# Router logits and layer 1 values from one product per token tile, and mask products of two experts on separate row groups, in a two-layer attention and mixture-of-experts kernel

## The edit

The router's weights and the value weights lie side by side in `small` as two blocks of 68 columns, each 64 value columns and 4 router columns. One product of 136 columns per token tile takes the place of z1 and v1. Two tiles share a bank, so the job has two banks, `zv 0` and `zv 1`, claimed together where z1 was claimed. Both are given back by the fourth ScalarE copy of the values, and the claim of v1 is gone. VectorE adds the router's bias in two instructions and ScalarE copies the values in four, at the place in its list where it made two copies.

The mask product of an expert reads 32 rows (0 to 31, or 64 to 95) in place of 128. For the experts 1 and 2, and 3 and 4, the two mask products are issued one behind the other on the two row groups, each into its expert's bank, ahead of both hidden products; the others are issued singly. `gmT` gets the mask in rows 0 to 7 and 64 to 71 from one instruction over 72 rows.

```diff
+ZV = P + NE
-    "z1_made": 1, "route1": 8, ... "v1_made": 1, "v1_copied": 2,
+    "zv_made": 2, "route1": 9, ... "v1_copied": 4,
 # the plan of the banks
-        add(b, "z1", "route1", 1)
+        for pair in range(2):
+            add(b, ("zv", pair), "v1_copied", 4)
         for j in range(4):
             add(b, ("rope", j), "rope", (1, 2, 4, 5)[j])
             if j == 2:
-                add(b, "pick", "route1", 7)
-        add(b, "v1", "v1_copied", 2)
+                add(b, "pick", "route1", 8)
         if more:
             q_jobs(b + 1, 0, range(Q_THIRD, HH))
         add(b, ("hidden", 0), "gelu_made", 1)
...
+        def zv_parts(b, pair):
+            return bank(b, ("zv", pair))[:, 0:2 * ZV].rearrange("p (n c) -> p n c", n=4)
-        gm = gmT[0:NE, :]
+        gm = gmT[0:64 + NE, :]
 # TensorE
-                o = claim("z1")
+                zv = [claim(("zv", pair)) for pair in range(2)]
...
                 for t in range(NT):
-                    mm = pe.matmul(o[:, NE * t:NE * (t + 1)], xT[:, P * t:P * (t + 1)], wgate, start=True, stop=True)
-                mm.then_inc(sem["z1_made"], 1)
+                    mm = pe.matmul(zv[t // 2][:, ZV * (t % 2):ZV * (t % 2 + 1)], xT[:, P * t:P * (t + 1)], wzv, start=True, stop=True,
+                                   skip_group_check=True)
+                    if t % 2:
+                        mm.then_inc(sem["zv_made"], 1)
...
-                o = claim("v1")
-                for t in range(NT):
-                    mm = pe.matmul(o[:, P * t:P * (t + 1)], xT[:, P * t:P * (t + 1)], wv1, start=True, stop=True)
-                mm.then_inc(sem["v1_made"], 1)
                 if more:
                     queries(up_next, claim_next, 0, range(Q_THIRD, HH))
...
+                def masks(experts):
+                    for r, e in enumerate(experts):
+                        rows = slice(64 * r, 64 * r + 32)
+                        pe.matmul(claim(("hidden", e)), selw[rows, e, :], gmT[rows, :], start=True, stop=False, skip_group_check=True)

                 def hidden(e):
-                    o = claim(("hidden", e))
-                    pe.matmul(o, selw[:, e, :], gmT[:, :], start=True, stop=False, skip_group_check=True)
+                    o = bank(b, ("hidden", e))
                     three(o, [w[:, e, :] for w in w1], [m[:, :] for m in xTs], first=False).then_inc(sem["hidden_made"], 1)
                     if e:
                         down1(e - 1)
+                masks([0])
                 hidden(0)
...
-                for e in range(1, NE):
-                    if e not in EXPERT_AT.values():
+                dense = [e for e in range(1, NE) if e not in EXPERT_AT.values()]
+                for n in range(0, len(dense), 2):
+                    masks(dense[n:n + 2])
+                    for e in dense[n:n + 2]:
                         hidden(e)
 # ScalarE, behind cast_queries(range(6)) and round_part(0, 0, 0)
-                scalar.wait_ge(sem["v1_made"], up("v1_made", 1))
-                for k in range(2):
-                    scalar.activation(v1g[:, :, :, k, ...], bank(b, "v1")..., ACT.Copy).then_inc(sem["v1_copied"], 1)
+                scalar.wait_ge(sem["zv_made"], up("zv_made", 2))
+                scalar.wait_ge(sem["route1"], up("route1", 2))
+                for pair in range(2):
+                    for k in range(2):
+                        scalar.activation(v1g[:, 2 * pair:2 * pair + 2, :, k, ...], zv_parts(b, pair)[:, :, 0:P // 2]..., ACT.Copy).then_inc(sem["v1_copied"], 1)
 # VectorE
-                dve.wait_ge(sem["z1_made"], up("z1_made", 1))
-                step(up, "route1", dve.tensor_tensor(R[1], bank(b, "z1")[:, 0:NT * NE]..., bgw, ALU.add))
+                for pair in range(2):
+                    dve.wait_ge(sem["zv_made"], up("zv_made", pair + 1))
+                    dve.tensor_tensor(R[1][:, 2 * pair:2 * pair + 2, :]..., zv_parts(b, pair)[:, :, P // 2:ZV // 2]..., bgw, ALU.add).then_inc(sem["route1"], 1)
+                count["route1"] = 2
+                dve.wait_ge(sem["route1"], up("route1", 2))
...
-                step(up, "route1", dve.tensor_scalar(gm, ohT[0:NE, :], 1.0, -MASKED, ALU.subtract, ALU.mult))
+                step(up, "route1", dve.tensor_scalar(gm, ohT[0:64 + NE, :], 1.0, -MASKED, ALU.subtract, ALU.mult))
```

More of the change, by code:

```diff
@@ L78 @@
     "stats1": 4, "moments1": 4, "biased1": 1, "scales1": 1, "xn1_ready": 4, "x1T_made": 1, "x1T_copied": 1, "splits1": 2,
-    "z1_made": 1, "route1": 8, "pick_turned": 1, "rope_in": 4, "rope": 10, "rope_cast": 4,
+    "zv_made": 2, "route1": 9, "pick_turned": 1, "rope_in": 4, "rope": 10, "rope_cast": 4,
     "q_parts_stored": 48, "k_parts_stored": 48,
-    "parts_loaded0": 64, "parts_loaded1": 32, "parts_loaded2": 32, "v1_filled": 3, "v1_made": 1, "v1_copied": 2, "rough1_made": NMJ * NG, "max1": NMJ * NG,
+    "parts_loaded0": 64, "parts_loaded1": 32, "parts_loaded2": 32, "v1_filled": 3, "v1_copied": 4, "rough1_made": NMJ * NG, "max1": NMJ * NG,
     "max1_parts": 3 * NG, "maxT1_made": NG, "maxT1_copied": NG, "max1_stored0": 8 * NG, "max1_stored1": 8 * NG, "max1_rows0": 8 * NG, "max1_rows1": 8 * NG,
@@ L325, in build @@
         small = sb("small", [P, 3 * P + 8 + 8 + 8 + 8 + 4], F32)
-        wv1, wo1, ident = small[:, 0:P], small[:, P:2 * P], small[:, 2 * P:3 * P]
-        wr = small[:, 3 * P:3 * P + 8]
-        wgate = small[:, 3 * P + 8:3 * P + 16]
+        wzv, wo1, ident = small[:, 0:ZV], small[:, ZV:ZV + P], small[:, ZV + P:ZV + 2 * P]
+        wr = small[:, ZV + 2 * P:ZV + 2 * P + 8]
         bg = small[:, 3 * P + 16:3 * P + 24]
@@ L874, in _ @@
                     queries(up_next, claim_next, 0, range(Q_SECOND, Q_THIRD))
-                o = claim("z1")
+                zv = [claim(("zv", pair)) for pair in range(2)]
                 if not more:
-                    unread_products(o, 10)
+                    unread_products(zv[0], 10)
                 pe.wait_ge(sem["x1T_copied"], up("x1T_copied", 1))
                 for t in range(NT):
-                    mm = pe.matmul(o[:, NE * t:NE * (t + 1)], xT[:, P * t:P * (t + 1)], wgate, start=True, stop=True)
-                mm.then_inc(sem["z1_made"], 1)
+                    mm = pe.matmul(zv[t // 2][:, ZV * (t % 2):ZV * (t % 2 + 1)], xT[:, P * t:P * (t + 1)], wzv, start=True, stop=True,
+                                   skip_group_check=True)
+                    if t % 2:
+                        mm.then_inc(sem["zv_made"], 1)
                 pe.wait_ge(sem["splits1"], up("splits1", 2))
@@ L887, in _ @@
                         turn(claim("pick"), lambda t: picks[:, 3 * 32 * t:3 * 32 * t + P],
-                             lambda t: pe.wait_ge(sem["route1"], up("route1", 6)) if t == 0 else None, BF16).then_inc(sem["pick_turned"], 1)
-                o = claim("v1")
-                for t in range(NT):
-                    mm = pe.matmul(o[:, P * t:P * (t + 1)], xT[:, P * t:P * (t + 1)], wv1, start=True, stop=True)
-                mm.then_inc(sem["v1_made"], 1)
+                             lambda t: pe.wait_ge(sem["route1"], up("route1", 7)) if t == 0 else None, BF16).then_inc(sem["pick_turned"], 1)
                 if more:
                     queries(up_next, claim_next, 0, range(Q_THIRD, HH))
-                pe.wait_ge(sem["route1"], up("route1", 7))
+                pe.wait_ge(sem["route1"], up("route1", 8))
                 pe.wait_ge(sem["heads_added"], up("heads_added", 1))
@@ L900, in _ @@
                 add_product(ohT, b2p[:, :], True, False)
-                pe.wait_ge(sem["route1"], up("route1", 8))
+                pe.wait_ge(sem["route1"], up("route1", 9))
+                def masks(experts):
+                    for r, e in enumerate(experts):
+                        rows = slice(64 * r, 64 * r + 32)
+                        pe.matmul(claim(("hidden", e)), selw[rows, e, :], gmT[rows, :], start=True, stop=False, skip_group_check=True)
                 def hidden(e):
-                    o = claim(("hidden", e))
-                    pe.matmul(o, selw[:, e, :], gmT[:, :], start=True, stop=False, skip_group_check=True)
+                    o = bank(b, ("hidden", e))
                     three(o, [w[:, e, :] for w in w1], [m[:, :] for m in xTs], first=False).then_inc(sem["hidden_made"], 1)
@@ L954, in values_job @@
                     if g == 0 and i == 0:
-                        pe.wait_ge(sem["v1_copied"], up("v1_copied", 2))
+                        pe.wait_ge(sem["v1_copied"], up("v1_copied", 4))
                     o = bank(b, ("pv1", g // 2))
@@ L973, in _ @@
                     if slot in EXPERT_AT:
+                        masks([EXPERT_AT[slot]])
                         hidden(EXPERT_AT[slot])
@@ L1143, in _ @@
                 scalar.wait_ge(sem["v1_filled"], up("v1_filled", 3))
-                scalar.wait_ge(sem["v1_made"], up("v1_made", 1))
-                for k in range(2):
-                    scalar.activation(v1g[:, :, :, k, :, VO * k:VO * k + DH1].rearrange("p t g h d -> p (t g) h d"),
```

(25 more changed lines are left out.)

## What the kernel has to compute

```python
# layer 1, for each sequence; xn is the layer norm of x, 512 x 128
q, k, v = jnp.split(xn @ w_qkv, 3, axis=-1)          # 16 heads of width 8, rotary q and k
att = jax.nn.softmax(jnp.where(causal_mask, -jnp.inf, q @ k.T * scale))
attention = (att @ v) @ w_out

logits = xn @ Wg + bg                                # 8 experts
idx = jnp.argmax(jax.nn.softmax(logits), axis=-1)    # one expert per token
h = jax.nn.gelu(jnp.einsum('th,ehi->tei', xn, W1) + b1, approximate=False)
y = jnp.einsum('tei,eih->teh', h, W2) + b2
x = x + attention + jnp.take_along_axis(y, idx[:, None, None], axis=1)[:, 0, :]
```

## The kernel as it stood

| | |
|---|---|
| time, median of 3 runs | 1132.27 us (1131.09 to 1133.28) |
| profiled execution: its time, its span | 1132.61 us, 1130.5 us |
| granted TensorE clock, mean | 0.995 of full speed |
| TensorE matmul busy | 1072.6 us, 95% |
| VectorE, ScalarE, GpSimd busy | 793.7 us (70%), 559.3 us (49%), 245.2 us (22%) |
| chain of work that ended last, by engine | PE 65%, DVE 13%, ACT 4%, DMA 4%, issue 3% |

### One profiled run, no edit

The page is one execution under the profiler, slowest core; times in us unless marked ns, Lnnn a source line. Parts: engine busy times, 40 slices in busy tenths (PEclk is TensorE's granted clock), DMA queues, the critical chain, the costliest instruction groups (busy, mean ns, idle before and its releaser), DMA issues.

```text
span 1130.5 us, 34936 instructions
## 1 busy us (share of the span) xinstructions
PE 1072.6 (95%) x14754; PEld 769.3 (68%) x14754; DVE 793.7 (70%) x1992; ACT 559.3 (49%) x1033; POOL 245.2 (22%) x537
## 2 busy tenths in 40 slices
PE   7899999999999999999999999999999999999998
PEld 6677747786477864778558775678746777477863
DVE  7778776677765776666867678667776678764673
ACT  4535465354643646445473455644466364643335
POOL 3121042111421113220241203401043110411113
PEclk8999999999999999999999999999999999999999
DMA  8000310012000120003100040100410003000220
GB/s 303 22 5 10 91 27 21 4 54 60 14 22 3 62 54 13 22 3 95 22 21 13 2 99 17 32 3 2 100 27 21 4 21 81 17 22 3 66 49 11
DMA packets 34846, 43.02 MB, mean 38 GB/s; under 512 B 3722, under 2 KB 29346, under 8 KB 34658
## 3 DMA queue, kind: packets, MB, share of 16 engines
q1 hardware_dynamic: 34692, 40.80, 13.3%
HBM read 25.58 MB, written 15.20 MB: 36 GB/s over the span
## 4 chain that ended last, share of the span: by engine, by line
PE 65%; DVE 13%; ACT 4%; DMA 4%; issue 3%; POOL 2%; SPq 1%; POOLq 0%; DVEq 0%; ACTq 0%
DVE mx L1638 9%; PE banks L585 7%; PE banks L569 7%; PE banks L961 6%; PE banks L571 6%; PE banks L570 6%; PE banks L945 4%; PE banks L732 4%; PE banks L773 3%; PE banks L801 3%; PE banks L933 3%; PE banks L578 3%; DMA KS<-scratch 2%; PE banks L829 2%; POOL big L1241 2%
## 5 line engine op out<-in xcount | busy, mean ns | idle before, releaser
L1638 DVE TENSOR_REDUCE mx<-banks 128x1 f32<-128x384 f32 (+3 forms) x352 | 204.6, 632 | 68.5 <-PE banks L933 67.2
L1181 ACT ACTIVATE big<-banks 128x512 f32<-128x512 f32 (+1 forms) x352 | 176.1, 560 | 104.0 <-PE banks L945 103.6
L1260 POOL TENSOR_SCALAR_AFFINE_SELECT big<-big 128x128 f32<-128x128 f32 (+2 forms) x352 | 123.6, 351 | 414.3 <-ACT big L1181 403.7
L1011 ACT ACTIVATE big<-banks 128x512 f32<-128x512 f32 x192 | 114.5, 598 | 136.2 <-PE banks L571 122.7
L1241 POOL TENSOR_SCALAR_AFFINE_SELECT big<-big 64x512 f32<-64x512 f32 x96 | 67.6, 705 | 293.3 <-ACT big L1098 283.1
L945 PE MATMUL banks<-QS,KS 98*128 98x256 bf16 (+3 forms) x512 | 113.3, 300 | 7.6 <-DMA QS<-mrows 4.9
L933 PE MATMUL banks<-KS,QS 96*128 96x384 bf16 (+3 forms) x512 | 117.0, 299 | 0.0
L1083 ACT ACTIVATE act<-banks 128x512 f32<-128x512 f32 x64 | 38.4, 600 | 133.1 <-PE banks L571 133.1
L961 PE MATMUL banks<-big 128*32 128x512 f32 (+3 forms) x1024 | 95.5, 445 | 8.4 <-POOL big L1260 8.1
L1155 ACT ACTIVATE act<-banks,small 128x512 f32<-128x512 f32 x64 | 43.9, 686 | 88.6 <-PE banks L571 88.6
L1499 DVE SCALAR_TENSOR_TENSOR x<-banks,rt,x 128x128 f32<-128x128 f32 x256 | 71.9, 344 | 10.2 <-PE banks L732 8.7
(11 more groups left out here) (233 smaller groups left out, 2140.8 us busy)
## 6 DMA issues: line engine op xcount, KB each, us to landing
scratch<-big SPq DMA_DIRECT2D x16, 384.0 KB, 3.0
QS<-scratch SPq DMA_DIRECT2D x32, 192.0 KB, 3.9
KS<-scratch SPq DMA_DIRECT2D x32, 192.0 KB, 4.7
scratch<-big SPq DMA_DIRECT2D x16, 256.0 KB, 2.4
xin<-in_x SPq DMA_DIRECT2D x8, 256.0 KB, 2.8
x<-in_x SPq DMA_DIRECT2D x8, 256.0 KB, 3.1
scratch<-big SPq DMA_DIRECT2D x16, 128.0 KB, 2.3
out<-hn SPq DMA_DIRECT2D x8, 256.0 KB, 2.4
```

The costliest lines, as they stand in the source:

```text
L1011: scalar.activation(dst, src, ACT.Copy).then_inc(sem[done], 1)
L1181: scalar.activation(ring[:, m % RING, 0:w * k], bank(b, ("scores1", m))[:, 0:w * k], ACT.Exp)\
L1260: pool.affine_select(out=block_, in_=block_, compare_op=ALU.is_ge, fill=0.0, base=0, pattern=[[0, k], [1, P]], channel_multiplier=-1).then ...
L1638: dve.reduce_max(mx1[:, 0, t, h0:h0 + k], bank(b, ("rough1", slot))[:, 0:w * k].rearrange("p (h k) -> p h k", h=k), AX)\
```

## A guess before measuring

TensorE's chain from the first rope product to the last dense expert was taken to set the end; 1.3 us fall-back less 0.44 us for masks left +0.85 us per sequence, +6.8 us in eight: 1139.0 us, range 1133.5 to 1143.0 us.

## Measured

The edit cost 1.2% of the run time.

| | before | after |
|---|---|---|
| first measurement, median | 1132.73 us (4 runs) | 1147.18 us (4 runs, 1139.62 to 1150.87) |
| measured again in the experiments, median | 1131.22 us (13 runs) | 1144.09 us (4 runs, 1143.48 to 1144.57) |
| profiled execution: its time, its span | 1132.61 us, 1130.5 us | 1147.29 us, 1145.6 us |
| granted TensorE clock, mean | 0.995 | 0.993 |
| TensorE weight loads, one to a matmul | 14754 | 14690 |

The change makes the kernel slower: the ratio is 1.0121 (95% interval 1.0069 to 1.0174), and in the second measurement 1.0113 (1.0089 to 1.0136), which is +12.9 us.

A forecast was written before the change was run, and what follows sets the result against it.

The forecast's parts named there:

- The ropes start as before: Before the ropes: the combined product takes the router's place, which took 1.03 us for 8 columns, without delaying the ropes.
- The 0.89 us of value products: Behind rope 3 on TensorE: the four value tiles, 0.89 us per sequence, go from there.
- Query 7 waits for ScalarE's last value copy: Query 7 takes the bank of zv 0, free near 523.6 us against a 522.32 us start; TensorE falls back 1.3 us.
- That little would be absorbed: Stages behind query 7 follow TensorE or the same ScalarE queue, so little of the +0.85 us per sequence was expected absorbed.
- Two mask products overlap and gain 0.44 us per sequence: Dense experts on TensorE: a mask product adds 0.22 us; if two on separate row groups overlap, a sequence gains 0.44 us.
- +10.4 us for the values: At query 7: TensorE falls back 1.3 us per sequence, value products already gone, counted over eight sequences.
- 3.5 us for the masks: Mask products of the experts: a gain of 0.44 us per sequence from overlap, counted over eight sequences.

## Looking back

### Why the forecast had the direction right and the size wrong

**Main cause.** The kernel became about 13 us slower (1144.1 against 1131.2 us in the second measurement), and two causes are shown, each by a run of its own. The mask products on 32 rows cost 6.4 us: with them alone the kernel took 1138.97 against 1132.55 us. The combined product cost 4.0 us, because its two banks are released late: with it alone the kernel took 1136.59 us; with ScalarE's value copies also moved ahead of its rounding of the first rotated tile it took 1125.12 us. So the late copies cost 11.5 us and hid a gain of 7.4 us. That makes 10.4 us. Of the 2.4 us left some 1.8 us go with TensorE's clock, by an estimate from the mean granted clock, 0.9938 in the runs of the whole change and 0.9953 in those of the kernel before.

**The ropes start as before: right.** The forecast held that a 136-column product per tile takes the room of the 8-column one. It took 1.17 us for 1.03 us, and from its start to the first rope product it is 1.10 us now and was 1.09 us before. The 0.89 us of value products per sequence are gone from the chain. With the copies early the kernel was 7.4 us faster (interval 5.0 to 9.9 us), which agrees with 8 x 0.89 = 7.1 us, but not as closely as it looks: at the place itself, from the first rope product to query 7, 0.64 us are gained in the sequence that was looked at.

**Query 7 waits for ScalarE's last value copy: right, and sized too high.** The forecast counted the bank plan seven claims on and found query 7, the last layer 0 query product of the next sequence, in the bank of the first two token tiles. The profile shows that wait, 7 times, 11.4 us in all. TensorE was expected to fall back 1.3 us per sequence beside before. From the first rope product to query 7 it is 4.99 us against 4.02 us, 0.97 us. The four copies took 0.76 us, not 1.0 us, and VectorE's rotation came 0.11 us later (its add starts 2.82 us behind the first rope product, against 2.71 us), not 0.25 us. The forecast took this eight times, but the last sequence has no query 7. And less than that reaches the end: the combined product with late copies costs 4.0 us (interval 2.2 to 5.8 us), where eight times 1.3 us had been expected and seven times 0.97 us is 6.8 us. That little would be absorbed was too strict. The profile does not show where the difference goes: the wait for the keys' DMA went from 2.9 to 1.6 us, but TensorE's waits other than those for the copy are 52.1 us in all against 51.7 us. By the estimate from the granted clocks (0.9959 against 0.9948 on average) some 1 us of it is the clock.

**Two mask products overlap and gain 0.44 us per sequence: wrong, and this is the step that failed.** The forecast took the 0.22 us that a mask product adds, and subtracted two of them. The pair does overlap: in the chain two masks add 0.32 us, no more than one does. But the forecast left out what a product on another set of rows does to its neighbours. A single mask on 32 rows with the product behind it adds 0.32 + 0.43 = 0.75 us, where it was 0.22 + 0.23 = 0.45 us, so +0.30 us for experts 0, 5, 6 and 7. A pair, with both hidden products, adds 0.32 + 0.43 + 0.23 = 0.98 us against 0.90 us, +0.08 us, for experts 3 and 4. For experts 1 and 2 it costs nothing more, because before, too, the mask of expert 1 added 0.32 us, behind products on 64 rows; so the profile before already held a price for such a change. That is 4 x 0.30 + 0.08 = 1.28 us more per sequence instead of 0.44 us less: 10.2 us by the chain, of which 6.4 us reach the end; what takes up the rest is not shown. In the timeline the weight load behind a mask starts 0.32 us behind the mask's own, after 0.23 us of standing still, where it had followed in 0.12 us. With every mask on rows 0 to 31, singly, and nothing else changed the kernel took 1144.13 us, +11.6 us, so the cost belongs to the change of rows and not to the pairs or the bank claimed early; the pairs about halve it.

The Trainium skill names what such a change does in "TensorEngine Tiling (Array Packing)", under Tiling Modes, Key Properties: "Changing tiling mode (not just tile) drains the TensorE". The trace agrees, with 0.30 us for one trip from 128 rows to 32 and back, and 0.10 us for the way from 64 rows to 128.

**The sum.** The forecast was +10.4 us for the values less 3.5 us for the masks; the runs gave +4.0 us and +6.4 us. Its range ended at 1143.0 us. Two errors with opposite signs, 6.4 us too much for the values and 9.9 us too little for the masks, hid most of each other, so its +6.8 us looks closer than its reasons were, and the direction, though right, rests on one of its two terms only. Of the 12.9 us, 10.4 us are the two parts, and most of the rest is the clock: less the estimate from the granted clocks, the parts give 6.3 and 4.8 us and the whole change 11.1 us. Why the whole change spent more time at the lower clock stays open. In both of its profiles one wait at query 7 is followed by a stretch at the lower clock of about 3.5 us, with TensorE busy for 0.69 and 0.70 us of the 2 us that hold most of the wait; but the kernel before has such a stretch behind another idle time, near 360 us, and two further ones in the kernel after, near 48 and 92 us, lie ahead of the first place that the change touches.

### What to carry to other kernels

When one job takes over another's bank, follow both its readers to the end and count the claims on to who takes that bank next: here a late copy of no urgency stopped the engine that sets the time, and one move of a line on ScalarE made +4.0 us into -7.4 us. Price a matmul on fewer rows together with the product ahead of it and the one behind it; where both neighbours use 128 rows, a lone one on 32 rows costs more than one on 128, and a pair only about breaks even. Put small products of the same rows next to each other, or leave the rows zero and use all 128.

### What the runs showed of the hardware

Two bf16 matmuls of 512 columns on rows 0 to 31 and 64 to 95 add no more time together than one does (0.32 us either way). Going from 128 rows to 32 and back adds 0.30 us around a lone one, of which 0.10 us lies at the mask product and 0.20 us at the product behind it; the weight load behind it starts 0.32 us behind the mask's own, not 0.12 us. A mask on 128 rows added 0.32 us behind products on 64 rows and 64 columns, and 0.22 us behind products on 128 rows.

Products with float32 weights of 128 by 128 took 1.17 us for four tiles with 136 columns, and 1.03 us with 8: here the columns hardly counted. The first four runs of the whole change took 1139.62 to 1150.87 us, at mean granted clocks from 0.997 down to 0.989; by the estimate from these clocks 9.2 of the 11.3 us between them are the clock's.
